# Own call lists for the first two and last three periods of a software-pipelined decoder layer, and weight preparation on three engines

## The diff under test

- The loop runs periods 2 to 62. Periods 0 and 1 and the last three are written out, each engine with its own order. In them work of two or three sequences is interleaved as it is possible there; for example TensorE's `bcdt(1)` now stands ahead of `y_pair(0, 0)`, and in the last periods `w_o(last - 1, 0)` stands ahead of the last attention's `scores(last, 1, 0)`.
- The loop's own order also differs, on every engine. Among other moves, TensorE's `w_o(f, 0)` and `w_o(f, 1)` now come several calls after the turn of a period, behind `v_tile`, `xcT`, `in_z`, `q_pair`, turns and scores; in the loop before, `w_o(a, 0)` stood behind `v_tile(m, 0)` and `layer(f, 2, 3)` in the same period as the last `values`.
- w_in comes in three transfers with a semaphore each (B, C and dt columns; x columns; z columns). ScalarE makes the hi halves of w_in, wq and wkv, VectorE the lo halves, GpSimd does cw1. TensorE waits for the part that a call needs (`set_w` 1 to 5) instead of for all of it. xT has semaphores of its own.
- VectorE's clearing of all of PSUM is cut to 128 columns of two banks.

```diff
+            def weights(s, n):          # ScalarE
+                if n < 3:
+                    cs = (slice(2 * DI, WIN), slice(0, DI), slice(DI, 2 * DI))[n]
+                    sc.wait_ge(w_in_in[n], 16)
+                    act(w_in_hi[:, :, cs], w_raw[:, :, cs], ACT.Copy, scale=0.5 if n == 2 else 1.0).then_inc(set_hi, 1)
+                else:
+                    sc.wait_ge(w_rest_in, 16 * 13)
+                    act(wq_hi[:, :, :], wq_raw[:, :, :], ACT.Copy, scale=float(HD) ** -0.5)
+                    for k in range(KT):
+                        t = act(wkv_hi[:, k, :], wkv_raw[:, k, :], ACT.Copy)
+                    t.then_inc(set_hi, 1)
...
-            e.memset(psum[:, :, :], 0.0)
+            for b in ring_turn:
+                e.memset(banks[b][:, 2 * P:3 * P], 0.0)
...
-            ve.wait_ge(w_in_in, 16)
-            ts(w_raw[:, :, DI:2 * DI], w_raw[:, :, DI:2 * DI], 0.5, None, ALU.mult).then_inc(set_split, 1)
-            split(w_raw, w_in_hi, w_in_lo).then_inc(set_dve, 1)
+            weights(0, 1)               # VectorE: lo = raw - hi
+            weights(0, 0)
...
-            split(cw1_raw, cw1_hi, cw1_lo)
-            split(wq_raw, wq_hi, wq_lo)
-            split(wkv_raw, wkv_hi, wkv_lo)
+            def weights(s):             # GpSimd
+                po.wait_ge(w_rest_in, 16 * 13)
+                e.tensor_copy(cw1_hi[:, :, :], cw1_raw[:, :, :]).then_inc(set_cw, 1)
+                po.wait_ge(set_cw, 1)
+                tt(cw1_lo[:, :, :], cw1_raw[:, :, :], cw1_hi[:, :, :].bitcast(F32), ALU.subtract).then_inc(set_cw, 1)
...
# TensorE, first period
             bcdt(0)
             in_x(0, 0)
             in_x(0, 1)
+            in_z(0, 0)
             cb(0)
+            in_z(0, 1)
+            ctxT(0)
             dcT(0)
-            in_z(0, 0)
             xcT(0, 0)
+            bcdt(1)
             xcT(0, 1)
-            ctxT(0)
-            in_z(0, 1)
             y_pair(0, 0)
...
-            for p in range(NSEQ + 2):
+            for p in range(2, NSEQ - 1):
...
# TensorE, the loop, around the turn of a period
-                v_tile(m, 0)
-                layer(f, 2, 3)
-                w_o(a, 0)
+                v_tile(a, 0)
+                xcT(m, 0)
+                in_z(m, 1)
+                q_pair(a, 1)
+                turn(a, 1)
+                scores(a, 1, 0)
+                xcT(m, 1)
+                turn(a, 2)
+                w_o(f, 0)
...
+            last = NSEQ - 1
...
+                layer(last - 2, 2, 1)
+                w_o(last - 1, 0)
+                layer(last - 2, 2, 2)
+                w_o(last - 1, 1)
+                turn(last, 0)
+                scores(last, 1, 0)
...
+            e.dma_start(par[:, :], par_in[:, :]).then_inc(par_in_ok, 16)
+            for n, cs in enumerate((slice(2 * DI, WIN), slice(0, DI), slice(DI, 2 * DI))):
+                e.dma_start(w_raw[:, :, cs], w_in_[:, :, cs]).then_inc(w_in_in[n], 16)
```

More of the change, by code:

```diff
@@ new lines, in _ @@
+            y_pair(0, 3)
+            in_x(1, 0)
+            out_proj(0)
+            mean_square(0)
+            v_tile(0, 0)
+            x1T(0)
+            cb(1)
+            dcT(1)
+            in_x(1, 1)
+            k_tile(0, 0)
+            q_pair(0, 0)
+            in_z(1, 0)
+            scores(0, 0, 0)
+            k_tile(0, 1)
+            in_z(1, 1)
+            turn(0, 0)
+            scores(0, 0, 1)
+            q_pair(0, 1)
+            xcT(1, 0)
+            k_tile(0, 2)
+            scores(0, 1, 0)
@@ new lines, in _ @@
+            xcT(1, 1)
+            ctxT(1)
+            turn(0, 1)
+            turn(0, 2)
+            y_pair(1, 0)
+            y_pair(1, 1)
+            turn(0, 3)
+            scores(0, 1, 1)
+            k_tile(0, 3)
+            v_tile(0, 1)
+            bcdt(2)
+            scores(0, 2, 0)
+            v_tile(0, 2)
+            turn(0, 4)
+            y_pair(1, 2)
+            y_pair(1, 3)
+            turn(0, 5)
+            in_x(2, 0)
+            scores(0, 2, 1)
+            out_proj(1)
@@ new lines, in _ @@
+            turn(0, 6)
+            mean_square(1)
+            values(0, 0)
+            scores(0, 3, 0)
+            turn(0, 7)
+            turn(0, 8)
+            turn(0, 9)
+            scores(0, 3, 1)
+            turn(0, 10)
+            turn(0, 11)
+            x1T(1)
+            in_x(2, 1)
+            turn(0, 12)
+            in_z(2, 0)
+            q_pair(1, 0)
+            k_tile(1, 0)
+            values(0, 1)
+            values(0, 2)
+            scores(1, 0, 0)
+            turn(0, 13)
@@ L585, in _ @@
[L585 to L591, removed]
+                twisted(f)
                 layer(f, 0, 2)
                 glob(f, 1)
+                turn(a, 8)
+                turn(a, 9)
+                layer(f, 0, 3)
+                glob(f, 2)
+                turn(a, 10)
+                x1T(m)
+                turn(a, 11)
+                dcT(m + 1)
@@ L594, in _ @@
+                values(a, 1)
+                scores(a, 3, 1)
+                in_x(m + 1, 1)
+                q_pair(m, 0)
+                layer(f, 1, 1)
+                k_tile(m, 0)
+                layer(f, 1, 2)
+                cb(m + 1)
                 turn(a, 12)
                 turn(a, 13)
[L596 to L602, removed]
@@ new lines, in _ @@
+            turn(last - 1, 7)
+            glob(last - 2, 0)
+            out_proj(last)
+            mean_square(last)
+            layer(last - 2, 0, 0)
+            turn(last - 1, 8)
+            scores(last - 1, 3, 1)
+            values(last - 1, 0)
+            glob(last - 2, 1)
+            layer(last - 2, 0, 1)
+            glob(last - 2, 2)
+            turn(last - 1, 9)
+            x1T(last)
+            layer(last - 2, 0, 2)
+            twisted(last - 2)
+            layer(last - 2, 0, 3)
@@ new lines, in _ @@
+            values(last - 1, 1)
+            q_pair(last, 0)
+            k_tile(last, 0)
+            turn(last - 1, 10)
+            turn(last - 1, 11)
+            turn(last - 1, 12)
+            scores(last, 0, 0)
+            layer(last - 2, 1, 1)
+            turn(last - 1, 13)
+            turn(last - 1, 14)
+            layer(last - 2, 1, 2)
+            turn(last - 1, 15)
+            values(last - 1, 2)
+            layer(last - 2, 1, 3)
+            scores(last, 0, 1)
+            values(last - 1, 3)
@@ new lines, in _ @@
+            turn(last, 3)
+            layer(last - 1, 0, 0)
+            glob(last - 1, 0)
+            scores(last, 2, 1)
+            turn(last, 4)
+            v_tile(last, 1)
+            glob(last - 1, 1)
+            twisted(last - 1)
+            turn(last, 5)
+            scores(last, 3, 0)
+            turn(last, 6)
+            layer(last - 1, 0, 1)
+            turn(last, 7)
+            scores(last, 3, 1)
+            turn(last, 8)
+            glob(last - 1, 2)
+            turn(last, 9)
@@ new lines, in _ @@
+            layer(last - 1, 0, 2)
+            turn(last, 10)
+            v_tile(last, 2)
+            layer(last - 1, 0, 3)
+            turn(last, 11)
+            values(last, 0)
+            turn(last, 12)
+            values(last, 1)
+            values(last, 2)
+            turn(last, 13)
+            layer(last - 1, 1, 1)
+            turn(last, 14)
+            turn(last, 15)
+            layer(last - 1, 1, 2)
+            values(last, 3)
+            layer(last - 1, 1, 3)
+            w_o(last, 0)
@@ new lines, in _ @@
+            w_o(last, 1)
+            layer(last - 1, 2, 1)
+            layer(last - 1, 2, 2)
+            layer(last - 1, 2, 3)
+            x2_turn(last)
+            glob(last, 0)
+            layer(last, 0, 0)
+            glob(last, 1)
+            twisted(last)
+            layer(last, 0, 1)
+            layer(last, 0, 2)
+            glob(last, 2)
+            layer(last, 0, 3)
+            layer(last, 1, 1)
+            layer(last, 1, 2)
+            layer(last, 1, 3)
+            layer(last, 2, 1)
@@ L889, in _ @@
             decay(0, 7)
-            for p in range(NSEQ + 2):
-                f, a, m = p - 2, p - 1, p
+            bcdt_th(1)
+            square(0, 0)
+            square(0, 1)
+            conv(1, 0)
+            square(0, 2)
+            square(0, 3)
+            v_out(0, 0)
+            softplus(1)
+            x1_out(0)
+            cb_out(1)
+            conv(1, 1)
+            conv_th(1, 0)
+            k_out(0, 0)
+            q_out(0, 0)
+            gate_th(1, 0)
+            exp(0, 0)
@@ new lines, in _ @@
+            conv_th(1, 1)
+            k_out(0, 1)
+            exp(0, 1)
+            gate_th(1, 1)
+            decay(1, 0)
+            decay(1, 1)
+            exp(0, 2)
+            q_out(0, 1)
+            decay(1, 2)
+            x_high(2)
+            decay(1, 3)
+            k_out(0, 2)
+            ctx_out(1)
+            exp(0, 3)
+            turn_out(0, 1)
+            exp(0, 4)
+            decay(1, 4)
+            square(1, 0)
+            turn_out(0, 3)
+            decay(1, 5)
```

(326 more changed lines are left out.)

674 lines of the change are left out of this document (455 added, 219 removed).

## What the kernel has to compute

```python
# x: (64, 256, 256), ctx_1024: (64, 120, 256), float32
zxbcdt = u @ W_in.T                        # z (512) | xBC (544) | dt (8)
xBC = silu(conv(xBC)); dt = softplus(dt + dt_bias)
y = ssd(x * dt, A * dt, B, C) + x * D; y = y * silu(z)
y = y * rsqrt(mean(y * y) + 1e-5) * norm_w
x = layernorm(x + y @ W_out.T)             # the mixer, "m"
...
q = ln(x) @ Wq; k, v = concat(ln(ctx), ln(x)) @ Wkv
x = layernorm(x + softmax(q k^T) v @ Wout) # attention, 8 heads, 376 keys, "a"
...
for _ in range(3):                         # the coupled network, "f"
    tf = sigmoid(gelu(gelu(gelu(out @ w1) @ w2) @ w3) @ w4)
    coupling = 0.1 + range * (0.7 * gf + 0.3 * tf - 0.5) * 2.0
    out = out + coupling * twist(out)
x = layernorm(x + out)
```

## Baseline

| | before |
|---|---|
| median of 3 runs | 3972.59 us (3971.46 to 3975.63) |
| profiled execution: its time / its span | 3971.44 us / 3969.6 us |
| mean granted TensorE clock | 0.988 |
| TensorE busy | 3844.5 us (97%) |
| VectorE busy | 3195.3 us (80%) |
| ScalarE busy | 3187.6 us (80%) |
| GpSimd busy | 1727.0 us (44%) |
| instructions | 77174 |

### Its profile

The page is one execution under the profiler, slowest core; times in us unless marked ns, Lnnn a source line. Parts: engine busy times, 40 slices in busy tenths (PEclk is TensorE's granted clock), DMA queues, the critical chain, the costliest instruction groups (busy, mean ns, idle before and its releaser), DMA issues. The chain is left out here.

```text
span 3969.6 us, 77174 instructions
## 1 busy us (share of the span) xinstructions
PE 3844.5 (97%) x25984; PEld 3019.3 (76%) x25984; DVE 3195.3 (80%) x7215; ACT 3187.6 (80%) x7739; POOL 1727.0 (44%) x2824
## 2 busy tenths in 40 slices
PE   4999999999999999999999999999999999999996
PEld 3677777777777777777777777777777777777774
DVE  6688888888888888888888888888888888888873
ACT  3788888888888888888888888888888888888873
POOL 2344454444444444444444444444444444434431
PEclk7999999999999999999999999999999999999997
DMA  3121121121121121121121111111111111111210
GB/s 96 31 61 53 41 62 53 41 62 53 41 62 53 41 62 50 44 62 51 44 62 50 45 56 54 46 55 55 46 53 57 46 53 56 48 53 41 62 31 14
DMA packets 311802, 203.13 MB, mean 51 GB/s; under 512 B 54769, under 2 KB 310641, under 8 KB 311409
## 3 DMA queue, kind: packets, MB, share of 16 engines
q1 hardware_dynamic: 311408, 198.20, 17.2%
HBM read 180.17 MB, written 17.96 MB: 50 GB/s over the span
## 5 line engine op out<-in xcount | busy, mean ns | idle before, releaser
L780 ACT ACTIVATE prob<-psum,nmax 128x376 f32<-128x376 f32 x1024 | 585.4, 573 | 139.5 <-DVE nmax L1189 121.2
L1189 DVE TENSOR_REDUCE nmax<-psum 128x1 f32<-128x376 f32 x1024 | 534.3, 538 | 116.5 <-PE psum L428 116.4
L1476 POOL TENSOR_TENSOR Lm<-Lm,G 128x768 f32<-128x768 f32 x256 | 485.7, 1898 | 230.0 <-ACT Lm L717 230.0
L438 PE MATMUL psum<-ident,prob 128*128 128x128 f32 (+1 forms) x3072 | 498.5, 278 | 1.8 <-ACT probT L790 1.3
L1013 DVE SCALAR_TENSOR_TENSOR u<-psum,par,u 128x255 f32<-128x255 f32 (+5 forms) x960 | 449.7, 480 | 33.2 <-ACT u L658 3.9
L428 PE MATMUL psum<-kT,q_sb 64*128 64x376 f32 x2048 | 466.3, 528 | 2.7 <-ACT q_sb L753 1.4
L438 PEld LDWEIGHTS psum<-ident,prob 128*128 128x128 f32 (+1 forms) x3072 | 364.9, 145 | 119.3 <-issue 94.0
L1208 DVE COPY probT<-psum 128x384 f32<-128x384 f32 x512 | 281.4, 550 | 159.5 <-PE psum L438 157.5
L452 PE MATMUL psum<-probT,V 128*64 128x256 f32 (+1 forms) x3072 | 389.1, 388 | 3.8 <-ACT probT L790 3.5
L1530 POOL TENSOR_TENSOR h_a<-h_a,cpl 128x512 f32<-128x512 f32 x64 | 88.9, 1388 | 681.3 <-DVE h_pre L1275 681.3
L247 PE MATMUL psum<-x_hi,w_in_hi 128*128 128x256 f32 (+1 forms) x1152 | 354.9, 308 | 15.7 <-DVE x_lo L1009 13.0
(11 more groups left out here) (215 smaller groups left out, 11078.7 us busy)
## 6 DMA issues: line engine op xcount, KB each, us to landing
Lm<-cum_row SPq DMA_DIRECT2D x64, 1024.0 KB, 5.2
Lm<-cum_row SPq DMA_DIRECT2D x64, 512.0 KB, 6.6
invT<-inv_row SPq DMA_DIRECT2D x256, 128.0 KB, 3.0
xT_sb<-in_xT SPq DMA_DIRECT2D x64, 256.0 KB, 3.0
x_sb<-in_x SPq DMA_DIRECT2D x64, 256.0 KB, 3.3
result<-out_sb SPq DMA_DIRECT2D x64, 256.0 KB, 2.2
inv_row<-inv_t SPq DMA_DIRECT2D x512, 1.0 KB
ctx_sb<-in_ctx SPq DMA_DIRECT2D x64, 120.0 KB, 2.4
```

What stands on the lines that cost most here:

```text
L438: t = tr(banks[b][0:m, j * P:(j + 1) * P], prob[:, r, j0:j0 + m], ident[:, :])
L780: act(prob[:, r, :], b[:, 0:NK], ACT.Exp, bias=nmax[:, n:n + 1], accum_out=psum_row[:, n:n + 1]).then_inc(a_exp, 1)
L1189: e.tensor_reduce(nmax[:, n:n + 1], banks[bank_of["sc", s, n]][:, 0:NK], AX.X, ALU.max, negate=True).then_inc(d_max, 1)
L1476: tt(pair, pair, G[:, :].unsqueeze(1).broadcast_to([P, 2, TRI]), ALU.mult).then_inc(l_Lm, 1)
```

## Measured

New time over old: 0.9819, so faster.

| | before | after |
|---|---|---|
| median of 4 runs | 3973.58 us (3971.46 to 3975.63) | 3901.55 us (3900.12 to 3903.52) |
| ratio | | 0.9819 (95% interval 0.9802 to 0.9836) |
| span of the profiled execution | 3969.6 us | 3898.0 us |
| TensorE busy | 3844.5 us (97%) | 3841.3 us (99%) |
| ScalarE busy | 3187.6 us (80%) | 3414.0 us (88%) |

What follows compares the result with a forecast made beforehand. The prediction took TensorE to bound the kernel, with only idle and slow-clock time to win. It summed 25 + 5 + 11 + 4 = 45 us, shaded to 42, so 3930 us, with a range of 3903 to 3955 us.

Steps and rivals of the forecast that it cites:

- TensorE bounds the kernel and its work does not change, so only idle and slow-clock time can be won: Whole kernel: TensorE is busy 3637.4 of 3660 us from 180 to 3840 us, leaving at most 22.6 us there.
- At the start, 25 us of idle and 5 us of clock: First 120 us, 55.4 us of them idle: 25 us of idle goes, and a denser start holds the clock up for 5 us.
- three waits: TensorE's waits at the start: 13.0 us for VectorE's splitting, then 10.1 and 11.4 us behind a gate and weight preparation.
- The two waits of 10.1 and 11.4 us behind gates: Start: attacked by earlier context and gate, preparation on three engines, and sequence 1's projections filling the hole.
- The first wait: Start: the first matmul's 13.0 us wait for VectorE's splitting loses only about 2 us, as the transfer of w_in remains.
- the hole: Start: idle time of TensorE that sequence 1's projections fill, with context and gate earlier and preparation on three engines.
- At the end, 11 us: End, 41.8 us idle in 130 us: better overlap of the last two attentions and networks takes perhaps 11 us off.
- The part said to be fixed: End: sequence 63's network runs alone for 38 us, a serial chain that no list can shorten.
- In the middle, 4 us: Loop: output projection moved away from values it waits for; 4 of 22.6 us credited, since another order can bring new waits.
- The way to the other side: Loop: new order leaves about 1.2 us wait in each of 61 periods, 73 us lost, about 4005 us; slower given 0.07.
- Shaded by 3 us for overlap of the steps: Whole sum: 45 us lowered to 42 us for what the steps may share.

## Review

### Why the prediction was wrong in its sizes

The kernel became 72.0 us faster (3973.58 to 3901.55 us), and 42 us had been forecast, with 3903 us as the low end of the range. The main cause is the written call lists at the two ends. With the new loop run on through the last three periods in place of their lists the changed kernel took 3931.6 us (30.0 us more), and with the new loop run over the first two in place of theirs 3923.0 us (21.5 us more). With the lists kept, but one transfer for w_in, VectorE alone splitting all weights and all of PSUM cleared, it took 3905.6 us (4.0 us more). Taken as additive, which was not tried, these make 55.5 of the 72.0 us. The trace puts 10.9 us more in the middle, and there the loop's new order is the cause: sixty periods take 3583 to 3584 us in each of those three kernels, as in the changed one, against 3595 us before. The last 5.6 us are not attributed.

- *TensorE bounds the kernel and its work does not change, so only idle and slow-clock time can be won.* Right. Its busy time went from 3844.5 to 3841.3 us, its idle time from 125.1 to 56.7 us (span less busy time). The small change of busy time hides 12.6 us less at the two ends, where the granted clock rose, and 9.4 us more between them.
- *At the start, 25 us of idle and 5 us of clock.* Somewhat small: 36.2 us by the first store. In the first 120 us idle time fell by 25.3 us, but that match is in part luck: the forecast counted three waits, and a fourth, 12.2 us for VectorE's `Cz`, went too, while four others, of 2.6 to 4.4 us each, came or grew. The two waits of 10.1 and 11.4 us behind gates went as forecast, down to one of 3.5 us: VectorE no longer stands 7.8 us for the context ahead of the first gate, nor splits weights for 15.2 us ahead of the second. The first wait lost 3.6 us where about 2 was said. Another 5.7 us of idle time lay between 120 and 180 us, which the sum had left out. The 5.2 us that remain are TensorE's busy time up to the first store, 164.7 and then 159.5 us for nearly the same matmuls, at a granted clock of 0.90 and then 0.93; they agree with the 5 us for the clock. That the hole was to be filled by lists and preparation alike was half wrong: with VectorE making all halves again the kernel took 3903.3 us, 1.8 us more, which is not clear of the spread of the runs.
- *At the end, 11 us.* This is the step that failed most: 24.4 us from the store of sequence 60 on. The rows had the 15 us between the networks of sequences 62 and 63, and the forecast took less than that for the whole end. The gap shrank from 15.3 to 1.0 us. The other 10 us came ahead of it: from the store of sequence 60 to the end of network 62 it took 95.5 us, and takes 85.5, and the gap shrank because the end of attention 63 now runs beside network 62: its output projection begins 6.3 us ahead of that network's last call on TensorE, and began 2.9 us behind it before. The sum also had no term for busy time at the end, which fell by 7.4 of the 24.4 us, at a granted clock of 0.84 and then 0.88. The part said to be fixed was fixed: 38.5 us for the last network, and 38.3 after.
- *In the middle, 4 us.* 10.9 us, with the reason right and the size too small. The 15.9 us in which the output projection waited for the normalized output went, all of them, and with them the uneven periods (59.5 to 61.2 us, one of 63.0). In return each period takes 59.70 us, where undisturbed ones took 59.5 before; TensorE has no waits in it, so its own stream is longer by 0.2 us in the new order (3581.6 us busy in sixty periods, 3572.2 before). Which pairs of neighbours cost that was not isolated.
- *The way to the other side, a new wait of about 1.2 us in each period, for 73 us.* It did not come in the new loop. Such a wait can arise: in the loop before, the output projection moved three calls later, with its reader on VectorE one call later, gave a new wait of 1.0 us in each of 60 periods and 4050.5 us, 79 us more than before. Moved four calls later without its reader it gave 4447.1 us.
- *Shaded by 3 us for overlap of the steps.* Without ground: the terms stand for separate stretches, and each came out larger than its estimate.

The new order also makes ScalarE change its function table more often: 571 loads instead of 378. Before, the groups ahead of the exponentials and of the network's first activation were

```profile
L780 ACT ACT_TABLE_LOAD x186 | 238.6, 1283 | 3.3
...
L822 ACT ACT_TABLE_LOAD x62 | 79.5, 1283 | 1.1
```

After, the exponentials still have 191, and the network's first activation has 188, where it had 62; another 61 now stand ahead of its second (L1035):

```profile
L991 ACT ACT_TABLE_LOAD x191 | 245.1, 1283 | 3.4
L1033 ACT ACT_TABLE_LOAD x188 | 241.2, 1283 | 3.3
```

193 more at 1.283 us are 248 us of ScalarE. Its busy time rose by 226 us, its busy share from 80% to 88%. It cost nothing that can be seen, since TensorE waited for no engine between 180 and 3780 us. The Trainium skill, "ScalarE: Activation LUTs", section "What ACT_TABLE_LOAD costs", gives about 1283 ns for the load and about 1380 ns of draining, 2.66 us for a switch. The trace agrees on the load alone. Around one switch ScalarE's timeline after the change reads:

```profile
3838.71 0.37 ACT L1037 ACTIVATE h<-psum,par 128x128 f32<-128x128 f32 x1
3839.10 1.28 ACT L991 ACT_TABLE_LOAD   x1
3840.39 0.57 ACT L991 ACTIVATE prob<-psum,nmax 128x376 f32<-128x376 f32 x1
```

The activation ahead of it ends at 3839.08 us and the one behind it starts at 3840.39, so this switch costs 1.31 us. The 540 switches between 180 and 3780 us with no wait beside them cost 1.30 to 1.32 us each; the measurement decides.

### What to carry to other kernels

In a pipelined kernel whose bounding engine is 99% busy in the middle, look at the two ends: the loop's list with holes in it was a poor order here, and own lists for 5 of 66 periods were worth 51 us, while spreading the weight preparation over idle engines brought no more than about 2 us. Price an end by chains: take what must run alone (38 us here) as fixed, and count every gap ahead of it in full, not a part of it. In a full in-order list no call moves alone; its reader on the other engine, and what stands behind that reader, move in time with it, so a call moved by a few places can cost far more than the wait that it removes (79 and 471 us here, for 16 us of waits).

### What was not expected of the hardware

The landing time of one and the same DMA transfer varies: each of the 256 that spread the inverse sums back from DRAM (128 KB) took 2.8 to 4.5 us from issue to landing, median 3.0. In the loop before, 15.9 us of TensorE's waits in the middle stand behind its reader, up to 1.7 us in one period. In the new loop, whose whole order differs, the same transfers took 2.8 to 4.7 us, TensorE waited for none of them in the middle, and 59 of 60 periods agreed within 0.1 us. An engine can be 88% busy, with 571 table loads of 1.283 us in its stream, and not hold up TensorE once between 180 and 3780 us. A move of one call that only makes the engines wait for each other cost 471 us in 64 sequences (4447.1 us against 3975.8). The granted clock of the middle fell from 1.00 to 0.93, between the full level of 2.4 GHz and the half level of 1.2 GHz, and the same matmuls took 249 us longer in sixty periods, while the idle time grew by 201 us: the waits cost less than the clock that fell with them.
